# A selective-scan stage: GpSimd takes a quarter of the products with C, the second half's B copies are made earlier, and dt*x is issued straight behind the scans

## What was changed

Of the eight pairs of states, the pairs 2 and 6 (`POOL_SG`) are now multiplied by C on GpSimd instead of VectorE, in place in `HS`, behind GpSimd's product for two units later. GpSimd reads C from a new SBUF tile `CB`, which ScalarE copies from PSUM once for each pair and half, at the first channel tile (4 copies of 128x1024 in an iteration); for the other three tiles of these pairs TensorE spreads no C. TensorE's sum for such a unit waits for GpSimd's product. The copies of the second half's B rows are spread over units 26 to 33 in place of 31 to 38. `times_u` stands between the scans of pair 5 and the product with C that follows them, instead of behind that product. GpSimd's addition that prepares dt for the next tile (`dta`) moves from pair 3 to pair 2.

```diff
+        CB = view(24592, 2 * SP2 * TH).rearrange("p (g s t) -> p g s t", g=2, s=SP2)
...
+        POOL_SG = (2, 6)
+
+        def b_copied(n):
+
+            if n + 1 < NSG:
+                return n + 1
+            k = n - (NSG * (ND - 1) + 2)
+            return NSG + k if 0 <= k < NSG else None
+
+        def pool_c(n):
+
+            return m_unit(n)[3] in POOL_SG
+
+        def kept_c(n):
+
+            return pool_c(n) and m_unit(n)[2] == 0
+
+        def spread_c(n):
+
+            return kept_c(n) or not pool_c(n)
+
+        def before(which, n):
+
+            return sum(which(k) for k in range(n))
+
+        def dve_c(n):
+            return not pool_c(n)
...
             rms_power(0, 1)
 
+            def times_kept_c(k):
+
+                _, kth, _, ksg = m_unit(k)
+                hs = HS[k % len(HS)]
+                pool.wait_ge(S("h"), SP2 * (k + 1))
+                if kth < NTH - 1:
+                    pool.wait_ge(S("hl"), k + 1)
+                pool.wait_ge(S("Ce"), before(kept_c, k + 1))
+                nc.gpsimd.tensor_tensor(hs, hs, CB[:, POOL_SG.index(ksg)], ALU.mult).then_inc(S("hP"), 1)
+
             for n in range(NM):
...
-                if sg == 3 and jt + 1 < NJT:
+                if sg == 2 and jt + 1 < NJT:
...
                                         BB[:, SP2 * sg:SP2 * (sg + 1), :], ALU.mult).then_inc(S("dB"), 1)
+                if n >= 2 and pool_c(n - 2):
+                    times_kept_c(n - 2)
+            times_kept_c(NM - 2)
...
-                if n + 1 < NM and ahead[2] == 0:
-                    spread_b(ahead[1] * NSG + ahead[3])
+                if b_copied(n):
+                    spread_b(b_copied(n))
+                if n >= 1 and kept_c(n - 1):
+                    _, _, _, ksg = m_unit(n - 1)
+                    act.wait_ge(S("Cg"), before(spread_c, n))
+                    if before(pool_c, n - 1):
+                        act.wait_ge(S("hP"), before(pool_c, n - 1))
+                    A(CB[:, POOL_SG.index(ksg)], PS[:, c_bank(0):c_bank(0) + SP2, :], ACT.Copy).then_inc(S("Ce"), 1)
...
-                dve.wait_ge(S("Cg"), n + 1)
+                dve.wait_ge(S("Cg"), before(spread_c, n + 1))
...
-                if n >= 1:
+                if jt + 1 < NJT and sg == 5:
+                    times_u(jt + 1)
+                if n >= 1 and dve_c(n - 1):
                     times_c(n - 1)
                 if n >= NSG and sg == 3:
                     gate(jt - 1)
-                if jt + 1 < NJT and sg == 5:
-                    times_u(jt + 1)
...
-                    ahead = m_unit(n + 2)
-                    if n + 2 < NM and ahead[2] == 0:
-                        spread_b(ahead[1] * NSG + ahead[3])
-                    if n >= 1:
-                        pe.wait_ge(S("hC"), n)
-                    for ss in range(SP2):
-                        ins = MM(bank(c_bank(ss)), sel[:, DS + SP2 * sg + ss, :], BCP[:, half(th)],
-                                 start=True, stop=True)
-                    ins.then_inc(S("Cg"), 1)
+                    if b_copied(n + 1):
+                        spread_b(b_copied(n + 1))
+                    if spread_c(n):
+                        if before(dve_c, n):
+                            pe.wait_ge(S("hC"), before(dve_c, n))
+                        if before(kept_c, n):
+                            pe.wait_ge(S("Ce"), before(kept_c, n))
+                        for ss in range(SP2):
+                            ins = MM(bank(c_bank(ss)), sel[:, DS + SP2 * sg + ss, :], BCP[:, half(th)],
+                                     start=True, stop=True)
+                        ins.then_inc(S("Cg"), 1)
                 if n >= 1:
...
-                    pe.wait_ge(S("hC"), k + 1)
+                    if pool_c(k):
+                        pe.wait_ge(S("hP"), before(pool_c, k + 1))
+                    else:
+                        pe.wait_ge(S("hC"), before(dve_c, k + 1))
```

More of the change, by code:

```diff
@@ L700, in scalar_program @@
                 jt, th, j, sg = m_unit(n)
-                ahead = m_unit(n + 1)
                 if sg == 0:
```

## What the kernel has to compute

```python
A = -jnp.exp(A_log)
def step(h, ts):
    dt_t, B_t, C_t, u_t = ts
    dA = jnp.exp(dt_t[..., None] * A)
    h = h * dA + (dt_t * u_t)[..., None] * B_t[:, None, :]
    y = jnp.einsum('bds,bs->bd', h, C_t)
    return (h, y)
h0 = jnp.zeros((B_, d_inner, d_state), x.dtype)
_, ys = jax.lax.scan(step, h0, xs)
y = ys.transpose(1, 0, 2) + xc * D
y = y * jax.nn.silu(z)
return y @ out_proj_w.T
```

## Baseline

| | us |
|---|---|
| median of 3 runs | 10458.52 |
| lowest, highest | 10444.76, 10460.83 |
| the profiled execution, its own time | 10454.55 |
| its span in the profile | 10452.9 |
| busy: VectorE (DVE) | 8114.3 (78%) |
| busy: TensorE matmul (PE) | 7977.8 (76%) |
| busy: ScalarE (ACT) | 4258.4 (41%) |
| busy: GpSimd (POOL) | 3733.5 (36%) |
| mean granted TensorE clock | 0.893 of full speed |

### One profiled run, no edit

How to read it: one execution, slowest core, us unless ns; L and a number is a source line. 1 busy time by engine, 2 the same in 40 slices (tenths; PEclk the granted TensorE clock), 3 DMA queues, 4 the chain that set the end, 5 groups by cost and what they waited for, 6 DMA issues and landing times. The chain is left out here.

```text
span 10452.9 us, 98748 instructions
## 1 busy us (share of the span) xinstructions
PE 7977.8 (76%) x32180; PEld 3842.6 (37%) x32180; DVE 8114.3 (78%) x12582; ACT 4258.4 (41%) x8183; POOL 3733.5 (36%) x2407
## 2 busy tenths in 40 slices
PE   5778787787867877777777778778777787787877
PEld 2343343433424334343333434324343243432434
DVE  5786968779687796877878778797787977869777
ACT  2434434254342533425335253343534434344342
POOL 1341614316143251422515235152341513416144
PEclk8898988989888898889989889898898988989889
DMA  3020020200202002020020200102011020100202
GB/s 73 1 43 8 4 46 0 49 1 8 42 0 49 1 9 42 0 49 1 15 36 0 49 1 21 30 0 50 1 30 21 0 50 1 39 11 4 46 0 49
DMA packets 248157, 229.92 MB, mean 22 GB/s; under 512 B 22918, under 2 KB 207494, under 8 KB 247446
## 3 DMA queue, kind: packets, MB, share of 16 engines
q1 hardware_dynamic: 247644, 223.49, 10.8%
HBM read 151.60 MB, written 70.25 MB: 21 GB/s over the span
## 5 line engine op out<-in xcount | busy, mean ns | idle before, releaser
L571 POOL TENSOR_TENSOR arena<-arena 128x1024 f32<-128x1024 f32 x1024 | 2410.2, 2354 | 2146.2 <-DVE arena L942 876.0
L710 ACT ACTIVATE PS<-arena,Aneg 128x512 f32<-128x512 f32 x2048 | 1413.5, 691 | 2046.8 <-DVE XNT L982 1080.6
L633 ACT ACTIVATE arena<-PS 128x512 f32<-128x512 f32 (+3 forms) x3072 | 1292.1, 508 | 887.1 <-PE PS L1145 881.1
L850 DVE TENSOR_REDUCE pm<-PS 128x1 f32<-128x512 f32 (+3 forms) x2048 | 1136.3, 583 | 440.6 <-PE PS L1125 289.5
L1242 PE MATMUL PS<-arena,sel 96*128 96x512 bf16 x2048 | 653.5, 402 | 1042.8 <-DVE arena L958 550.6
L1122 PE MATMUL PS<-arena 96*128 96x512 bf16 (+3 forms) x3072 | 1107.0, 380 | 299.8 <-PEq L1337 187.7
L543 POOL TENSOR_SCALAR_AFFINE_SELECT arena<-arena 128x512 f32<-128x512 f32 x512 | 326.3, 637 | 2251.2 <-ACT arena L633 2251.2
L1254 PE MATMUL PS<-arena,identf 128*128 128x512 f32 x2048 | 1071.4, 649 | 0.0
L1254 PE MATMUL PS<-XNT,identf 128*128 128x512 f32 x2048 | 971.8, 598 | 0.0
L1145 PE MATMUL PS<-arena 99*128 99x512 bf16 (+3 forms) x3072 | 887.5, 330 | 2.6
L1084 PE MATMUL PS<-identf,arena 128*128 128x128 f32 x1280 | 272.0, 374 | 787.4 <-POOL arena L533 673.3
(11 more groups left out here) (138 smaller groups left out, 13303.6 us busy)
## 6 DMA issues: line engine op xcount, KB each, us to landing
pieces_scratch<-arena SPq DMA_DIRECT2D x816, 64.0 KB
arena<-pieces_scratch SPq DMA_DIRECT2D x17, 1536.0 KB
arena<-in_x SPq DMA_DIRECT2D x17, 1024.0 KB, 5.5
U<-in_x SPq DMA_DIRECT2D x17, 1024.0 KB, 5.6
arena<-pieces_scratch SPq DMA_DIRECT2D x17, 1024.0 KB
arena<-pieces_scratch SPq DMA_DIRECT2D x34, 512.0 KB
out<-X SPq DMA_DIRECT2D x64, 256.0 KB, 12.3
arena<-pieces_scratch SPq DMA_DIRECT2D x34, 384.0 KB
```

Of the source, the lines that this page charges most:

```text
L571: nc.gpsimd.tensor_tensor(DB[:, n % 2], DTU[:, j, half(th)].unsqueeze(1).to_broadcast([P, SP2, TH]), BB[:, SP2 * sg:SP2 * (sg + 1), :], AL ...
L633: A(PT[s % len(PT)][:, hh, 0:w], bank(t_bank(n))[:, 0:w], ACT.Exp, scale=DH ** -0.5)\
L710: A(bank(da_bank(m)), DT[:, j, half(th)], ACT.Exp, scale=Aneg[:, j, SP2 * sg + ss:SP2 * sg + ss + 1]).then_inc(S("dA"), 1)
L850: V_.tensor_reduce(out=dst, in_=bank(u % 3)[:, 0:w], op=ALU.max, axis=AX.X, negate=True).then_inc(S("red"), 1)
```

## Timing with the edit

Run time went down by 2.7%.

| | before | after |
|---|---|---|
| median, us | 10457.64 (4 runs) | 10164.17 (4 runs, 10163.41 to 10182.06) |
| span of the profiled execution, us | 10452.9 | 10162.2 |
| busy: VectorE, us | 8114.3 | 7748.1 |
| busy: GpSimd, us | 3733.5 | 4341.6 |
| mean granted TensorE clock | 0.893 | 0.898 |

The kernel became faster: the ratio after to before is 0.9727, 95% interval 0.9712 to 0.9743, which is 293 us less.

The account below looks back on a forecast made before the run. VectorE was taken to bound the scan stage. Terms -284 (products), -110 (dt*x), -30 (B copies), +70 (new waits), +20 (C copies, TensorE) sum to -334, from 10458 to about 10120 us; likeliest 10110, range 10040 to 10220.

Parts of the forecast that it names:

- VectorE bounds the scan stage: Scan stage: VectorE is the limit, busy 98.57 of 100 us, so what leaves it counts in full until GpSimd fills up.
- dt*x: VectorE, scan stage: issued straight behind the scans, before GpSimd is released, it falls from 188.5 to about 80 us, 110 less.
- The moved products: VectorE, scan stage: 256 products with C leave, at 1.11 us each from start to start, 284 us less.
- The waits for GpSimd: VectorE, scan stage: with two DB buffers each C product delays the next B product, 70 us of new waits.
- steady part: VectorE's new waits after pair 6: 0.8 us per tile in the first half, 0.3 in the second, 70 us in all.
- The B copies: Half boundary of the scan stage: earlier B copies remove an estimated 30 us of waits.
- 20 us more had been set aside: Allowance of 20 us for ScalarE's four 1 us C copies per iteration, mostly hidden, with the denser TensorE work.
- The strongest other way: Scan stage: GpSimd becomes the limit, each moved product costs 2.35 us for 1.11, about 10775 us; chance of slower 0.02.

## Review

### Why the prediction was right, and which of its terms were off

**VectorE bounds the scan stage: right, and the main cause.** The kernel went from 10458 to 10164 us because work left the engine that limits this stage: the products with C on VectorE fell from 1219.3 to 918.8 us of busy time and dt*x from 188.5 to 85.3, and VectorE was still busy 97 to 98% of the stage behind its first tile. GpSimd rose there from 67 to 94% in the first half and from 66 to 89% in the second, and took the work at 2.35 us for each product without becoming the limit. From the first scan to the last product with C, the 16 scan stages took 278 us less (3900.0 to 3621.8).

**The moved products: mechanism right, size a little high.** The prediction took 1.11 us for each of 256, 284 us. VectorE's busy time in the scan stages, overlaps counted once, fell by 367 us (3772.9 to 3405.7). Dt*x makes 103 of them, so about 264 are the products, 1.03 us for each; why it is not 1.11 was not found. With all 256 products back on VectorE and the rest of the change kept, the kernel took 10348 us: net of all waits that they bring, they gained 184 us.

**dt*x: right.** The prediction expected it to fall from 188.5 to about 80 us, as it would no longer start while a product of GpSimd runs; it fell to 85.3. With dt*x alone put back behind the product, the kernel took 10300 us, 136 us more. Inside the scan stages it then met a running product of GpSimd 112 times of 112, and each time it ended about 0.55 us after that product, whether it had started 0.57, 0.89 or 0.95 us into it. The kernel before shows the same from the other side: there dt*x met a running product 80 times of 112 and took about 1.94 us. The other 32 times, in the first tile of each half, with the same place in the program but GpSimd idle, it took 0.68 us. One of these, with GpSimd idle from 3648.80 to 3649.80 (L942 is dt*x, L571 GpSimd's product of dt*x and B, L691 ScalarE's copy of B):

```profile
3648.99 0.68 DVE L942 TENSOR_TENSOR arena<-arena 128x512 f32<-128x512 f32 x1
```

```profile
3646.44 2.36 POOL L571 TENSOR_TENSOR arena<-arena 128x1024 f32<-128x1024 f32 x1 [1.63 <-ACT arena L691]
3649.80 4.66 POOL L571 TENSOR_TENSOR arena<-arena 128x1024 f32<-128x1024 f32 x2 [1.00 <-ACT arena L691]
```

The products with C, in contrast, read one operand from PSUM and took 1.19 us with GpSimd running. In the kernel after, where dt*x (3588.25 to 3588.91) is first, GpSimd's product pays instead:

```profile
3588.41 2.72 POOL L610 TENSOR_TENSOR arena<-arena 128x1024 f32<-128x1024 f32 x1 [0.25 <-DVE arena L1029]
```

The Trainium skill, "SBUF — State Buffer", section "Who interferes with whom", states the rule behind it: a VectorE instruction with two SBUF inputs contends with a GpSimd instruction that reads SBUF, whichever comes first holding off the other for the whole instruction; one with at most one SBUF input, outside the two-port modes, does not; and "Issue order, not op shape, decides who blocks". The traces here agree on all three: 1.95 us for dt*x when GpSimd was first; 2.72 us in place of 2.36 for GpSimd's product when dt*x was first; 1.19 us for the product with one input in PSUM.

**The waits for GpSimd: the term that was mis-sized.** The prediction counted 70 us of new waits, spread over the tiles, and took off 30 us for the earlier B copies, net 40. They rose by 100 us, from 81.6 to 181.7. Its steady part was too high: seven tiles of an iteration held 2.96 us, where it had 1.1 us for each pair of tiles of the two halves, 4.4 in all. The first tile it did not treat at all, and there the waits doubled, from 4.22 to 8.38 us an iteration, 67 us in 16. How late the scans of that tile start, counted from the first scan of the stage, separates the causes (us, means of 16 iterations; the last column is the first scan of the second tile):

| kernel | pair 4 | pair 5 | pair 6 | next tile |
|---|---|---|---|---|
| before | 17.34 | 20.71 | 24.67 | 31.39 |
| changed, no product moved | 17.39 | 20.75 | 25.52 | 32.24 |
| changed, none moved in this tile | 17.29 | 20.66 | 25.42 | 32.14 |
| changed | 17.40 | 22.01 | 27.37 | 33.25 |
| changed, B rows of pair 6 ahead of the sum | 17.28 | 21.90 | 25.87 | 31.75 |

Pair 4 starts at the same time in all five, to within 0.12 us, since it waits for a chain through TensorE, ScalarE and GpSimd that brings its B rows. So its longer wait (3.92 us in place of 1.74) is hardly a delay: it is mostly the 1.11 us of the product that left VectorE and shorter waits before it. A slow sum stands in that chain before the change (3.30 us, granted clock 0.56) and after it (3.57 us, 0.51); what a fast one there would give was not tested. Pair 5 starts 1.2 to 1.3 us later only where products of this tile were moved: GpSimd's product for it then stands behind GpSimd's own product with C. Pair 6 starts later still, since TensorE's sum now waits for GpSimd and the B rows of pair 6 stand behind that sum. With these B rows issued ahead of the sum, and nothing else changed, pair 6 started 1.5 us earlier, the waits for GpSimd fell by 16 us and the kernel took 10132 us, 32 us less: that part is shown. The later pair 6 of the second and third rows (0.85 and 0.75 us) goes with dt*x, which met a product of GpSimd in the first tile of those runs (1.46 us in place of 0.68).

**The B copies: small.** The prediction gave them 30 us. Without the moved products, but with the earlier copies and the earlier addition to dt, VectorE's waits for GpSimd were 59.7 us in place of 81.6, so the two together are worth about 22 us. Of these, 14 us are all the waits for GpSimd that the first tile of the second half had before the change, where the copies were moved; the prediction's 30 us were more than stood there.

**The sum.** Forecast was -334 us; measured -293 between the medians, -291 between the profiled spans. Less was gained by the products (20) and by dt*x (7), and the waits for GpSimd rose by 60 more than forecast. Against these 87 us stand 43: all other idle time of VectorE in the scan stages fell by 11 us (16 us fewer waits for C among them) where 20 us more had been set aside, and 12 us came outside the scan stages. No term of the prediction accounts for these 12: the stretch between two stages took about 398 or about 401.5 us in either kernel, the longer 10 times of 15 before and 4 of 15 after, and why is open. So the total came nearer to the forecast than its terms did, and that part is luck.

**The strongest other way** had GpSimd as the limit, at 10775 us. It did not come, though at 94% in the first half little more would fit.

### What to carry to other kernels

Price work that is moved off the limiting engine by the start-to-start distance in the timeline, and for each stretch by itself: where the engine waits for a chain (here the first tile), the moved work gains nothing there, and two moved products made it 1.1 us longer. When an instruction gets a new wait, look at what stands behind it in its engine's program and is needed by others; here moving two small matrix multiplications of TensorE ahead of it gave 32 us, 25 of them in the scan stages. And look for VectorE instructions with two SBUF inputs that start while GpSimd runs: issuing dt*x ahead of GpSimd's next product, with nothing else changed, was worth 136 us.

### What the runs showed of the hardware that was not expected

The place of one instruction for each tile was worth 136 us, against 184 for a quarter of the products: 112 dt*x, 1.2 us each, for an operation that takes 0.67 us when it starts first. Its place was worth more with the moved products (151 us of busy time, 236.5 against 85.3) than without them (91 us, 188.5 against 97.6): with GpSimd busier, dt*x in its old place met a running product 112 times in place of 80. The penalty is set by what is left of GpSimd's product: started 0.57, 0.95 or 1.44 us into one of 2.35 us, dt*x took 2.34, 1.95 or 1.46 us. The scans, which read the decay from PSUM and the input from SBUF, took 1.20 to 1.27 us before and after alike, though GpSimd had become the busier.
